# Moves at both ends of the routed stage of an attention and expert kernel: counting in two chains, one turn inside a product, sums behind two banks

### What is the reference?

```python
def _L0_ffn_ref(x, router_w, correction_bias, gate_w, up_w, down_w, shared_gate_w, shared_up_w, shared_down_w):
    xf = x.reshape(S, C)
    sg = xf @ shared_gate_w.T
    su = xf @ shared_up_w.T
    shared_out = jax.nn.silu(sg) * su @ shared_down_w.T
    topk_idx, w, _scores = _route(xf, router_w, correction_bias)
    combine = jnp.zeros((S, E), xf.dtype).at[jnp.arange(S)[:, None], topk_idx].add(w)
    g = jnp.einsum('sc,ech->esh', xf, gate_w)
    u = jnp.einsum('sc,ech->esh', xf, up_w)
    h = jax.nn.silu(g) * u
    hw = h * combine.T[:, :, None]
    routed = jnp.einsum('esh,ehc->sc', hw, down_w)
    return (shared_out + routed).reshape(B, T, C)
x = x + _L0_xattn_ref(_layernorm(x), ctx, ctx, ...)
x = x + _L0_ffn_ref(_layernorm(x), ...)
```

### Which lines change?

One-hot tile 10 moves from chunk 28 to chunk 29. The count of experts runs as two independent chains of additions, even and odd, which are added at the end. Block 0 is turned in the middle of the down product of chunk 35 instead of behind it, and its rows are gathered first (block 3's were). The down product of chunk 36 takes its banks in another order, and VectorE's sums of the first two banks wait for those two alone. Three of the gate matmuls of the first shared chunk behind the routed blocks go ahead of the last routed down product.

```diff
-HOT = {26: (0, 4), 27: (4, 7), 28: (7, 11), 29: (11, 14), 30: (14, 18), ...}
+HOT = {26: (0, 4), 27: (4, 7), 28: (7, 10), 29: (10, 14), 30: (14, 18), ...}
+BEGUN = 3
@@ shared_down(g)
-                for t in range(TB):
+                for i, t in enumerate(BANKS_FREE if g == AHEAD - 1 else range(TB)):
                     for n, (hv, wp) in enumerate(PARTS):
                         last = mm(bank[2 + t][:, :], ...)
+                    if g == AHEAD - 1 and i == 1:
+                        last.then_inc(s_cut, 1)
+                    if g == AHEAD - 2 and t == 1:
+                        pe.wait_ge(s_ss, AHEAD)
+                        turn_rows(0)
                 last.then_inc(s_sd, 1)
@@ start of the routed stage, TensorE
             pe.wait_ge(s_wlo_r, E)
-            pe.wait_ge(s_ss, AHEAD)
-            turn_rows(0)
             pe.wait_ge(s_sh32, AHEAD)
             turn_rows(1)
             pe.wait_ge(s_expert, 1)
@@ routed blocks, TensorE
+                if s == BLOCKS:
+                    pe.wait_ge(s_txe, on_tensor(BLOCKS - 1) + 1)
+                    gate_up_at(LAST[0], (0, BEGUN))
                 if s:
                     down(s - 1, of[s - 1])
...
-            pe.wait_ge(s_txe, on_tensor(BLOCKS - 1) + 1)
-            gate_up_at(LAST[0])
+            gate_up_at(LAST[0], (BEGUN, 6 * KC))
@@ shared_sum(k, order), VectorE
-                dve.wait_ge(s_sd, min(SH * (k + 1), AHEAD))
+                if k == CUT and order[0] == BANKS_FREE[0]:
+                    dve.wait_ge(s_cut, 1)
+                else:
+                    dve.wait_ge(s_sd, min(SH * (k + 1), AHEAD))
@@ counting, VectorE
-            link.done(V.memset(counted, 0.0))
-            for e in range(E - 1):
-                link.done(V.scalar_tensor_tensor(counted, cr_sb[:, R_BLK:R_BLK + COLUMNS], last_blk[:, e:e + 1],
-                                                 counted, ALU.is_ge, ALU.add))
+            link.start(V.memset(counted, 0.0))
+            link.done(V.memset(counted_odd, 0.0))
+            for e in range(0, E - 1, 2):
+                for n, v in ((e, counted), (e + 1, counted_odd)):
+                    if n < E - 1:
+                        link.start(V.scalar_tensor_tensor(v, cr_sb[:, R_BLK:R_BLK + COLUMNS], last_blk[:, n:n + 1],
+                                                          v, ALU.is_ge, ALU.add))
+                link.wait()
+            link.done(V.tensor_tensor(counted, counted, counted_odd, ALU.add))
@@ gathers, GpSimd
+            order[0:4] = [0, 1, 3, 2]
             copy_tokens(order[0], 0)
```

More of the change, by code:

```diff
@@ L72 @@
 PLACES = 22
-HOT = {26: (0, 4), 27: (4, 7), 28: (7, 11), 29: (11, 14), 30: (14, 18), 31: (18, 21), 32: (21, 25), 33: (25, 28), 34: (28, 32)}
+HOT = {26: (0, 4), 27: (4, 7), 28: (7, 10), 29: (10, 14), 30: (14, 18), 31: (18, 21), 32: (21, 25), 33: (25, 28), 34: (28, 32)}
 BLOCKS_BY_POOL = 1
@@ L201, in build @@
         xg = view(o2, [4, 2 * D], F16)
-        counted = view(o1 + 8 * KB, [COLUMNS])
+        counted, counted_odd = view(o1 + 8 * KB, [COLUMNS]), view(o1 + 9 * KB, [COLUMNS])
         router_rows = view(o2 + 8 * KB, [2 * KC, BLK], F16)
@@ L363, in build @@
         s_sofar = sem("chosen_so_far_ready")
+        s_cut = sem("cut_block_half_done")
         s_expert, s_picked = sem("block_experts_ready"), sem("picked_used")
@@ L983, in next_attention, with turn_rows @@
                 attention(n, t, 6)
+            def turn_rows(s):
+                p = on_tensor(s)
+                pe.wait_ge(s_xg[s % 4], 16 * (s // 4 + 1))
+                if p >= 2:
+                    pe.wait_ge(s_txe, p - 1)
+                for n in range(2 * KC):
+                    last = turn(bank16[p % 2][:, n * P:n * P + P], xg[:, s % 4, n * P:n * P + P], id16)
+                last.then_inc(s_tx, 1)
             for g in range(AHEAD):
@@ L1042, in experts @@
                     skip_runtime_bounds_check_because="VectorE counts at most E - 1 experts before a block")[1]
[L1044 to L1052, removed]
             def gate_up(s, e):
@@ L1094, in down, with gate_up_at @@
                 last.then_inc(s_rd, 1)
+            def gate_up_at(n, part=(0, 6 * KC)):
+                k, c = n // SH, n % SH
+                xt = turned_at(k)
+                if c == 0 and part[0] == 0:
+                    pe.wait_ge(*((s_xq[k], 16 * TB) if k in TURN_IN else (s_xt, 16 * k)))
+                for g, (s_done, s_used) in enumerate(((s_sg, s_ss), (s_su, s_sh32))):
+                    first, end = (max(0, min(3 * KC, v - g * 3 * KC)) for v in part)
+                    if first == end:
+                        continue
+                    pe.wait_ge(s_used, n - 1)
+                    for m, (xv, wp, kc) in enumerate((xv, wp, kc) for xv, wp in PARTS for kc in range(KC)):
+                        if not first <= m < end:
+                            continue
+                        at = kc * 2 * H + g * H
+                        last = mm(bank[GATE_UP[n % 2][g]][:, :], (gu_hi_s, gu_lo_s)[wp][:, c, at:at + H],
+                                  xt[:, xv * KC + kc, :], start=(m == 0), stop=(m == 3 * KC - 1))
+                    if end == 3 * KC:
+                        last.then_inc(s_done, 1)
             pe.wait_ge(s_whi_r, E)
             pe.wait_ge(s_wlo_r, E)
-            pe.wait_ge(s_ss, AHEAD)
-            turn_rows(0)
             pe.wait_ge(s_sh32, AHEAD)
@@ L1118, in _ @@
                     turn_h(s)
[L1121 to L1133, removed]
             def down_at(n):
```

### Where does the old version spend its time?

How to read it: one execution, slowest core, us unless ns; L and a number is a source line. 1 busy time by engine, 2 the same in 40 slices (tenths; PEclk the granted TensorE clock), 3 DMA queues, 4 the chain that set the end, 5 groups by cost and what they waited for, 6 DMA issues and landing times.

```text
span 995.5 us, 21034 instructions
## 1 busy us (share of the span) xinstructions
PE 983.8 (99%) x6750; PEld 601.3 (60%) x6750; DVE 649.9 (65%) x1506; ACT 380.4 (38%) x776; POOL 478.1 (48%) x540
## 2 busy tenths in 40 slices
PE   8999999999999999999999999999999999999998
PEld 7776644444444445557777777777777544444443
DVE  4977788874488898765555555555455375676765
ACT  3646454443445333324444444444444311111111
POOL 0725412131144577754445444454543376766662
PEclk9999999999999999999999999999999999999999
DMA  9735867868562721558889988889988579999675
GB/s 340 266 126 194 293 196 233 232 184 240 180 180 96 220 66 58 133 140 255 251 240 245 257 236 253 238 252 234 253 253 224 171 237 271 310 259 304 193 225 177
DMA packets 175484, 216.93 MB, mean 218 GB/s; under 512 B 101097, under 2 KB 112233, under 8 KB 174377
## 3 DMA queue, kind: packets, MB, share of 16 engines
q1 hardware_dynamic: 151640, 136.95, 46.6%
q0 software_dynamic: 23760, 78.79, 26.7%
HBM read 123.67 MB, written 69.22 MB: 194 GB/s over the span
## 4 chain that ended last, share of the span: by engine, by line
PE 84%; DVE 7%; DMA 4%; issue 2%; SPq 1%; ACT 1%; POOL 1%; another core or an unknown queue 0%; DVEq 0%; POOLq 0%; ACTq 0%
PE bank L1068 18%; PE bank L941 14%; PE bank L1131 14%; PE bank L1092 9%; PE bank L957 7%; PE bank L1144 7%; PE bank L1051 5%; PE bank L716 2%; PE bank L1082 2%; PE bank L793 1%; DMA arena<-in_x 1%; PE bank L696 1%; SPq L517 1%; PE bank L706 1%; DMA pt_dram<-arena 1%
## 5 line engine op out<-in xcount | busy, mean ns | idle before, releaser
L1068 PE MATMUL bank<-arena 128*128 x1716 | 211.1, 273 | 0.9 <-DVE arena L1608 0.9
L941 PE MATMUL bank<-arena 128*128 128x512 f16 x888 | 202.3, 379 | 0.5 <-DVE arena L1616 0.2
L1068 PEld LDWEIGHTS bank<-arena 128*128 128x128 f16 x1716 | 163.0, 98 | 26.5 <-issue 1.9
L2139 POOL DMA_INDIRECT arena<-y_dram,arena x128 | 137.0, 1071 | 76.8 <-issue 34.2
L2082 POOL DMA_INDIRECT arena<-xr_dram,arena x143 | 139.7, 977 | 58.4 <-issue 47.0
L941 PEld LDWEIGHTS bank<-arena 128*128 128x128 f16 x888 | 87.2, 99 | 101.0 <-DVE arena L1616 0.7
L1131 PE MATMUL bank<-arena 128*128 128x512 f16 x648 | 144.1, 379 | 0.0
L1092 PE MATMUL bank<-arena 128*128 x429 | 115.4, 378 | 0.8 <-ACT arena L1401 0.5
L1884 DVE SCALAR_TENSOR_TENSOR arena<-bank,arena 128x128 f32<-128x128 f32 x143 | 41.7, 292 | 109.7 <-ACT arena L1390 83.6
L1951 DVE SCALAR_TENSOR_TENSOR arena<-arena 128x512 f32<-128x512 f32 x128 | 95.4, 749 | 25.4 <-DMA arena<-y_dram,arena 19.8
L1131 PEld LDWEIGHTS bank<-arena 128*128 128x128 f16 x648 | 63.4, 98 | 76.5
(11 more groups left out here) (227 smaller groups left out, 1313.4 us busy)
## 6 DMA issues: line engine op xcount, KB each, us to landing
y_dram<-arena SPq DMA_DIRECT2D x143, 256.0 KB
arena<-in_x SPq DMA_DIRECT2D x8, 1024.0 KB, 12.5
xr_dram<-arena SPq DMA_DIRECT2D x16, 512.0 KB, 4.0
x_dram<-arena SPq DMA_DIRECT2D x8, 1024.0 KB, 5.8
arena<-in_gu_w SPq DMA_DIRECT2D x16, 512.0 KB, 3.5
out<-arena SPq DMA_DIRECT2D x32, 256.0 KB
arena<-x_dram SPq DMA_DIRECT2D x5, 1024.0 KB, 5.9
arena<-in_gu_w POOLq DMA_DIRECT2D x8, 512.0 KB, 4.8
```

What stands on the lines that cost most here:

```text
L941: last = mm(bank[half][:, :], (gu_hi_s, gu_lo_s)[wp][:, c, at:at + H], xt[:, xv * KC + kc, :], start=(n == 0), stop=(n == 3 * KC - 1))
L1068: last = mm(gate_up_bank(s, s)[:, 0:2 * H], rows[:, xv * KC + kc, :], only((gu_hi_r, gu_lo_r)[wp], e, slice(kc * 2 * H, (kc + 1) * 2 * H)) ...
L2139: pool.indirect_dma_start(out=ybuf[n % RING][:, e, :], out_offset=None, in_=y_dram[:, :], in_offset=bass.IndirectOffsetOnAxis(ap=row_of[:, ...
```

### How long did it take before?

| what | before |
| --- | --- |
| time, median of 3 runs | 997.05 us (996.57, 997.05, 1002.86) |
| time of the profiled execution | 997.35 us |
| its span in the profile | 995.5 us |
| TensorE (PE) busy | 983.8 us, 99% of the span |
| VectorE (DVE) busy | 649.9 us, 65% |
| GpSimd (POOL) busy | 478.1 us, 48% |
| ScalarE (ACT) busy | 380.4 us, 38% |
| TensorE busy from 420 to 440 us | 19.23 of 20 us |
| TensorE busy from 440 to 460 us | 18.96 of 20 us |
| TensorE busy from 775 to 900 us | 124.52 of 125 us |
| granted clock of TensorE in those stretches | 1.00 |

### What happened to the run time?

The edit hardly moved the run time (-0.26%).

| what | before | after |
| --- | --- | --- |
| time, median of 22 runs each, side by side | 996.90 us | 994.87 us |
| ratio to the kernel before | | 0.9974, 95% interval 0.9965 to 0.9984 |
| time of the profiled execution, its span | 997.35, 995.5 us | 994.71, 992.9 us |
| TensorE busy | 983.8 us | 982.7 us, 99% |
| VectorE, GpSimd, ScalarE busy | 649.9, 478.1, 380.4 us | 653.2, 474.9, 380.4 us |

The change saves 2.0 us by the medians. The ratio, which is formed from the runs and not from the two medians, makes it 2.6 us, with an interval of 1.6 to 3.5 us. The three places of the earlier trace rows look like this in the timeline of the kernel after (start us, us, engine, line, operation, [idle before <-releaser]).

What follows compares the result with a forecast made beforehand. TensorE was taken to bound the kernel, busy 983.8 of 995.5 us, so only its idle time could be won: 0.86 + 0.44 + 0.48 = 1.8 us off 997.05 gives 995.3 us, between 994.0 and 997.6.

Steps and rivals of the forecast that it cites:

- The one-hot wait, 0.86 us: Chunk 28: TensorE idles for VectorE's one-hots of the fourth tile; with three tiles there the wait goes, 0.86 us.
- The 0.44 us ahead of block 0's gate product: Start of routed stage: wait for block 0's copied rows goes, with block 0 turned earlier and chunk 36's hidden rows earlier.
- The counting, "perhaps 0.6 us sooner": Start of routed stage: VectorE's counting, 6.03 us for 15 additions, ends perhaps 0.6 us sooner, an estimate.
- The last down product, 0.48 us: End of routed stage: three gate matmuls of some 0.22 us each fill TensorE's 0.48 us wait for ScalarE.
- The earlier sums, counted as nothing: Second block: earlier sums free VectorE, but count nothing, as TensorE gives the gain back waiting for block 4's rows.
- The wait for block 4's gathered rows: TensorE waits 0.44 us there, as that gather still starts behind the whole of chunk 36's down product.

### Why was the prediction right on the time, and where one step failed?

The forecast was 995.3 us, 1.8 us off the kernel before, and 994.87 was measured, 2.0 us off. The main cause is the one-hot tile that moved (VectorE makes these tiles, and TensorE multiplies them to give each routed block its tokens): TensorE's wait for the tile in chunk 28 went, and that put it 1.1 us ahead. With that tile alone moved, TensorE went from chunk 28's first gate matmul to the first routed block's in 79.85 us, where a trace of the code without the move took 80.86. Second are the three early gate matmuls, 0.65 us, and third the shorter counting, 0.33 us.

These sizes come from traces, matmul by matmul: each alone is too small for its time to show, and with the tile alone moved the kernel took 996.87 us beside 997.10, an interval from 2.0 us less to 0.5 us more. The kernel after is set here against a second trace of the old code (a kernel with nothing but the early gate matmuls moved, which up to 780 us is the old code), in which VectorE was held up at the start of the routed stage as it is after. The terms are -1.06 and +0.21 (one-hots), -0.33 (start of the stage), -0.08 (up to block 4) and -0.65 (end): -1.9 us, beside the 2.0 by the medians. The first three go together: with the tile alone moved 1.01 us is won by the first routed block, and with the rest of the change 0.18 us more. Each side is one execution, and single executions differ by 0.5 to 0.9 us in places that the change does not touch.

- **The one-hot wait, 0.86 us.** That the wait goes with the tile was right. From the start of chunk 28's one-hot products to the next gate product TensorE went from 2.16 us (368.34 to 370.50) to 0.85 (367.94 to 368.79), and tile 10's products cost 0.25 us in the chunk behind: 1.06 us net. A new wait of 0.21 us at the last one-hots took a part back.
- **The 0.44 us ahead of block 0's gate product.** This is the step that failed. The prediction said that chunk 36's hidden rows (what VectorE makes of its gate and up products) come earlier, and that block 0, turned (transposed) by TensorE inside the product before, has its rows copied in time, so that the wait goes. In the kernel after TensorE waits 0.85 us for those hidden rows ahead of block 1's turn, and then 0.37 us in which nothing is computed while its sequencer loads the experts' numbers (a load of 0.78 us that begins at 430.37 us, with the turn itself). VectorE was late: three one-hots that take 0.76 us took 3.46 us while GpSimd subtracted expert 15's weights, 2.46 and 1.15 us. With the counting alone put back into one chain, the stretch from chunk 36's first gate matmul to block 0's took 10.54 us instead of 10.20. The old start, held up too, took 10.53 us, and 10.40 with the one-hot tile moved. So 0.33 us came from the counting, and nothing from the turn. With GpSimd's subtraction put behind the one-hots, the wait does go as predicted: the stretch takes 8.77 us with the new start, and 9.26 with the old one.
- **The trace that was read.** The one page of before came from an execution in which the subtraction began 0.13 us behind the last one-hots. A second trace of that code had a wait of 0.86 us there, and putting the subtraction later brought the kernel before from 996.59 to 995.84 us and the changed one to 993.19 us. So the prediction argued from a start of the stage that was some 1.3 us shorter than in another execution of the same code. Beside the trace that it read, the start of the stage did not get shorter but 0.93 us longer, 9.27 to 10.20 us.
- **The counting, "perhaps 0.6 us sooner".** The additions did fall from 6.03 to 5.21 us, but a second memset and the last addition cost most of it: from the first memset to the cast it is 6.30 to 5.97 us, 0.33.
- **The last down product, 0.48 us.** Right, and somewhat more: 0.65 us, three whole matmuls of 0.22 us. The down product begins 0.76 us behind the turn ahead of it, with the three matmuls between, and began 0.77 us behind it without them. The 0.48 us was idle time by modelled ends of matmuls.
- **The earlier sums, counted as nothing.** Right in size: from block 0's gate product to block 4's nothing changed, 12.68 us beside 12.76. But the reason given did not hold. Block 2's gate product came 0.4 us earlier, and that was given back by a wait of 0.63 us for VectorE's sums of the other two banks. The wait for block 4's gathered rows, where the prediction placed it, was 0.56 us, beside 0.62 in the second trace of the old code.

That the total came so near is partly luck: 0.44 us was counted where 0.33 us came by another way, 0.21 us was lost unseen, and the one-hots and the end were worth 0.37 us more than was said.

By the trace of before, the first wait has the same source as VectorE's delay at the start of the routed stage, which the prediction did not see. Ahead of it three one-hots that otherwise take 0.76 us took 2.57 us, and VectorE's next instruction 1.69 us instead of 0.68, beside GpSimd's subtractions for another expert:

```profile
364.04 2.57 DVE L1855 TENSOR_SCALAR arena<-arena 128x144 f16<-128x144 f16 x3
...
364.42 2.14 POOL L2048 TENSOR_TENSOR arena<-arena 128x1024 f16<-128x1024 f32 x1 [0.98 <-ACT arena L1347]
...
366.52 1.15 POOL L2049 TENSOR_TENSOR arena<-arena 128x512 f16<-128x512 f32 x1
366.54 1.69 DVE L1852 TENSOR_TENSOR arena<-arena 128x512 f16<-128x512 f16 x1
```

That is 2.8 us of delay, more than the 0.86 us that TensorE waited. So putting that subtraction later might have taken this wait away without moving a tile; no run tried it.

### What carries over to other kernels?

When TensorE is 99% busy, a small change has to be read as a sum of steps: match the two traces matmul by matmul and see where the offset jumps and where it is taken back, since intervals of some 0.1% on the times separate little. One trace is one execution: before a wait of half a microsecond is counted, see how narrowly the engines miss each other there, for another execution may have another wait. If VectorE and GpSimd work beside each other ahead of a point where TensorE waits for VectorE, order them by a semaphore: here that shortened the start of the routed stage of the changed kernel by another 1.43 us (10.20 to 8.77), beside the 2.0 us that the whole change had won. The order does not take the collision away, it moves it to a VectorE instruction that nothing waits for.

### What did the runs show of the hardware?

In these traces VectorE's float16 one-hots (128x144, one tensor and two scalars) do not run beside a GpSimd subtraction that began before them. In the kernel after, a listing of the three that collided, by line (durations in ns, least, median and most):

```profile
L1871 DVE TENSOR_SCALAR arena<-arena x3: 306/1193/2117, 416.1 to 419.2; 128x144 f16<-128x144 f16 x3
```

The first ends with the first GpSimd instruction (2.12 us), the second with the second (1.19 us), and the third is undisturbed; the next three take 302 ns each. GpSimd's first takes 2.46 us in the collision, and 2.13 us where one more wait made it begin behind the one-hots.

The Trainium skill, page "SBUF — State Buffer", section "SBUF: two separate sides", calls the port pair that VectorE and GpSimd share an exclusive lock. Of a GpSimd instruction and a VectorE instruction that runs in a two-port mode, or that has two inputs in SBUF while GpSimd reads SBUF, whichever starts first "gets the pair for the whole instruction; the other fully blocks". The 2.12 us and 1.19 us agree: one VectorE instruction gets through for each GpSimd instruction that ends. Which mode the one-hots run in, no run here shows.

Fifteen additions (128x144 float32) take 5.21 us in two chains and 6.03 us in one. In one chain each waits by a semaphore for the one before, and from start to start it is 0.404 us. In two chains the kernel waits once for each pair: within a pair the second addition starts 0.285 us behind the first, and the next pair 0.397 us behind that. So only every second addition is sooner, by some 0.12 us, and each still takes 0.36 to 0.37 us by itself (0.41 at most).
